# A graph layer in three sweeps: the split x kept in HBM, roots by logarithm and exponential, FFN rows turned by DMA

**Profile.** The page is one execution under the profiler, slowest core; times in us unless marked ns, Lnnn a source line. Parts: engine busy times, 40 slices in busy tenths (PEclk is TensorE's granted clock), DMA queues, the critical chain, the costliest instruction groups (busy, mean ns, idle before and its releaser), DMA issues.

```text
span 3325.0 us, 75443 instructions
## 1 busy us (share of the span) xinstructions
PE 2701.8 (81%) x18500; PEld 2030.0 (61%) x18500; DVE 2621.3 (79%) x8528; ACT 1839.6 (55%) x4816; POOL 2139.6 (64%) x1646
## 2 busy tenths in 40 slices
PE   5588888888877777777777771459999999999998
PEld 1466666666666666666666661236766667766666
DVE  7588888888589999999999996756666666666664
ACT  0466666666578898898889882003233322233221
POOL 1577777777688888888888871015555555555552
PEclk6799999999888888898889895559999999999999
DMA  8744444444356656566566653001111111111110
GB/s 245 63 103 98 103 104 96 103 102 98 78 117 143 141 135 147 134 140 144 134 147 136 139 125 64 0 13 41 49 49 48 51 49 46 49 48 49 51 50 32
DMA packets 192194, 304.64 MB, mean 92 GB/s; under 512 B 60461, under 2 KB 138606, under 8 KB 191998
## 3 DMA queue, kind: packets, MB, share of 16 engines
q0 software_dynamic: 106624, 128.86, 20.4%
q1 hardware_dynamic: 60126, 161.65, 16.3%
q10 hardware_dynamic: 25376, 13.31, 2.3%
HBM read 200.04 MB, written 103.85 MB: 91 GB/s over the span
## 4 chain that ended last, share of the span: by engine, by line
PE 39%; DVE 26%; issue 17%; ACT 6%; DMA 5%; DVEq 3%; POOL 2%; ACTq 1%; POOLq 0%; SPq 0%
PE bank L1399 37%; DVE area L1106 4%; DVE area L1126 3%; DVE area L1143 2%; DMA area<-in_L_gnn_embed_table,area 2%; DVE area L1179 2%; DVE area L1133 2%; DMA area<-in_node_type,area 2%; ACT area L809 1%; DVE area L943 1%; ACT area L799 1%; PE bank L1618 1%; DVEq L449 1%; ACT area L723 1%; DMA slot_tab<-area 1%
## 5 line engine op out<-in xcount | busy, mean ns | idle before, releaser
L618 POOL DMA_INDIRECT area<-agg_tab,area x392 | 632.8, 1614 | 121.5 <-issue 103.7
L823 ACT ACTIVATE area<-bank,b_c 128x512 f32<-128x512 f32 x392 | 269.6, 688 | 721.8 <-PE bank L1399 720.6
L651 POOL DMA_INDIRECT area<-layer_out,area x196 | 208.5, 1064 | 501.9 <-issue 284.7
L1399 PE MATMUL bank<-area,w_s 128*128 128x512 bf16 x2352 | 519.5, 381 | 7.0 <-issue 4.4
L1399 PE MATMUL bank<-w_s,area 128*128 128x256 bf16 x4704 | 521.4, 273 | 0.0
L1399 PE MATMUL bank<-g_f,area 128*128 128x256 f32 (+1 forms) x784 | 271.7, 507 | 289.5 <-DVE area L1106 289.5
L1399 PEld LDWEIGHTS bank<-w_s,area 128*128 128x128 bf16 x4704 | 460.3, 98 | 52.9
L1399 PEld LDWEIGHTS bank<-area,w_s 128*128 128x128 bf16 x2352 | 230.9, 98 | 277.6 <-issue 12.8
L1399 PE MATMUL bank<-area 128*128 128x256 f32 (+5 forms) x1678 | 337.3, 319 | 71.2 <-DVE area L901 29.1
L1399 PEld LDWEIGHTS bank<-g_f,area 128*128 128x128 f32 (+1 forms) x784 | 187.8, 251 | 336.8 <-issue 229.9
L1399 PEld LDWEIGHTS bank<-area 128*128 128x128 f32 (+3 forms) x1678 | 247.5, 167 | 144.8 <-issue 65.4
(11 more groups left out here) (293 smaller groups left out, 6040.0 us busy)
## 6 DMA issues: line engine op xcount, KB each, us to landing
area<-in_x SPq DMA_DIRECT2D x194, 512.0 KB, 4.1
layer_out<-area SPq DMA_DIRECT2D x97, 512.0 KB
agg_tab<-area ACTq DMA_DIRECT2D x1, 12800.0 KB, 59.8
area<-agg_tab,area POOLq DMA_INDIRECT x392, 4.7
area<-layer_out,area POOLq DMA_INDIRECT x196, 2.8
area<-row_tab,area POOLq DMA_INDIRECT x196, 2.4
layer_out<-area POOLq DMA_INDIRECT x196, 2.4
area<-in_edge_attr SPq DMA_DIRECT2D x1, 2744.0 KB
```

The source lines that it names most:

```text
L618: g.indirect_dma_start(x_r[:, k, j], None, agg_tab, bass.IndirectOffsetOnAxis(ap=idx_b[:, k, j:j + 1], axis=0), bounds_check=TABLE - 1, co ...
L651: g.indirect_dma_start(g_r[:, k, j], None, out, bass.IndirectOffsetOnAxis(ap=row_c[:, k, j:j + 1], axis=0), bounds_check=N - 1, oob_is_err ...
L823: sc.activation(h_f[:, m % 4], psum[2 + m % 4][:], ACT.Gelu_apprx_tanh, bias=b1_c[:, m:m + 1]).then_inc(h_act, 1)
L1399: return t_.matmul(o, lhs, rhs, start=first, stop=last)
```

**Starting point.**

- time, median of 3 runs: 3325.18 us (3324.78 to 3325.89)
- profiled execution, its own time: 3326.94 us, span 3325.0 us
- busy in the span: PE 2701.8, VectorE 2621.3, GpSimd 2139.6, ScalarE 1839.6 us
- DMA, 1400 to 2000 us (second sweep): 81.74 MB, 136 GB/s; the queue of gathers 31.3% of the 16 engines, the plain queue of loads and stores 28.4%
- a 512 KB load of x there, issue to landing: 4.2 us

**Computes.**

```python
xn = _layernorm(x)
# graph part: agg = segment_sum(embed[type][src] * (edge_feats @ W_dist + b) * cut, dst)
gnn = concat([xn, agg], 1) @ W_comb + b_comb
# linear attention over all rows, 4 heads of 32, 4 memory columns
q, k, v = split(rmsnorm(xn, g_pre) @ w_qkv)
q = softmax(q, over the 32 of a head) * SCALE
k = softmax(concat([mem_k, k]), over all rows)
ctx = einsum("bhdn,bhen->bhde", k, concat([mem_v, v]))
mix = rmsnorm(einsum(ctx, q) @ w_out + b_out, g_out) + xn
x1 = x + gnn + mix
# the better half of the rows, by a learned weight, goes through an FFN
x2 = _layernorm(x1)
w = x2 @ wr + br;  sel = the 24,999 rows of largest w
ffn = x2;  ffn[sel] += w[sel] * (gelu(x2[sel] @ w1 + b1) @ w2 + b2)
out = x1 + ffn
```

**Modification.** The first sweep stores each split block to a new table in HBM, and its ring of split buffers grows from two to four. The second sweep loads the split block, so that the normalising pass on ScalarE, the turn on TensorE, the split's copies on ScalarE and its subtractions on VectorE go. As the stored block is scaled by both roots, the output projection is multiplied by the reciprocal of the second root while it is added to x, and the exponential of q takes no scale. The row numbers for the gathers come by a small DMA in place of a VectorE copy, and the gathers are issued two before and two after GpSimd's scaling of q.

All inverse roots, GpSimd powers before, are exp(-0.5 ln v) on ScalarE with one Newton step of three VectorE operations; the activation tables are loaded by hand. In the second sweep VectorE's operations are put in another order, the mixing products use two pairs of banks in turn, and some small copies are done once for four blocks.

In the third sweep the normalised rows are split before they are turned, and both halves are turned by one DMA per block from SBUF to SBUF. Its pieces lie side by side, so that TensorE reads them in four runs of 128 columns.

The diff, cut to its core:

```diff
+        def split_block(s):
+
+            return xs_tab[bass.ds(s.n, 1)].rearrange("o p f -> p (o f)")
+                b = s - 4
+                if b.within(NB):
+                    wait(sp, xlo_ready, b.n + 1)
+                    sp.dma_start(split_block(b), xs_a[:, b.ring(4)].rearrange("p h k f -> p (h k f)")).then_inc(xs_stored[b.ring(4)], 16)
...
             sp.wait_ge(stage_a_done, 1)
+            for k in range(4):
+                sp.wait_ge(xs_stored[k], 16 * len(range(k, NB, 4)))
...
             def traffic_b(s):
                 ld, st = s + 3, s - 6
                 if ld.within(NB):
                     wait(sp, u_ready, (ld - 3).n)
                     sp.dma_start(x_r[0:rows_of(ld), ld.ring(4)], x_block(x_d, ld)).then_inc(xb_in[ld.ring(4)], 16)
+                    sp.dma_start(idx_b[:, ld.ring(4)], agg_row[:, bass.ds(ld.n * J, J)]).then_inc(xb_in[ld.ring(4)], 16)
+                    sp.dma_start(xs_b[:, ld.ring(4)].rearrange("p h k f -> p (h k f)"), split_block(ld)).then_inc(xsb_in[ld.ring(4)], 16)
                 if st.within(NB):
                     wait(sp, o_ready, (st + 1).n)
                     sp.dma_start(x_block(out, st), o_b[0:rows_of(st), st.ring(2)]).then_inc(o_stored[st.ring(2)], 16)
...
+
+            def turn_c(s):
+                if s.within(NC):
+                    k = s.ring(2)
+                    wait(sp, chi_ready, s.n + 1)
+                    wait(sp, clo_ready, s.n + 1)
+                    wait(sp, h_ps, (s - 1).of(FK, 1))
+                    sp.dma_start(xs_c[:, k], rows_s[:, k].rearrange("p h j c -> p (h j c)"), transpose=True).then_inc(xt_c[k], 16)
+
+            for n in range(NC):
+                turn_c(Step(None, n))
...
-                nxt = s + 2
-                if nxt.ring(2) == 0 and nxt.within(NB):
-                    k = nxt.ring(4) // 2
-                    wait(pool, pow_in_ready, nxt.of(1, 2) + 1)
-                    g.tensor_tensor(pow_out[:, k], pow_in[:, k], half_neg[:].rearrange("p (a b) -> p a b", a=2), ALU.pow).then_inc(pow_ready, 1)
...
-            def step_b(s):
+            def gather_b(s, js):
                 if s.within(NB):
                     k = s.ring(4)
-
-                    wait(pool, xn_ready, s.n + 1)
-                    wait(pool, idx_ready, s.n + 1)
-                    for j in range(J):
+                    if js[0] == 0:
+                        wait(pool, xb_in[k], s.of(32, 4) + 32)
+                    for j in js:
                         g.indirect_dma_start(x_r[:, k, j], None, agg_tab, bass.IndirectOffsetOnAxis(ap=idx_b[:, k, j:j + 1], axis=0),
                                              bounds_check=TABLE - 1, compute_op=ALU.add).then_inc(ag_in[k], 16)
+
+            def step_b(s):
+                gather_b(s, (0, 1))
                 t = s - 1
                 if t.within(NB):
                     n, k = rows_of(t), t.ring(2)
                     wait(pool, q_sums, 2 * t.n + 2)
                     qv = q_e[0:n, k].rearrange("p (h d) -> p h d", d=DH)
                     g.tensor_tensor(qv, qv, q_inv[0:n, k].unsqueeze(2).to_broadcast([n, 16, DH]), ALU.mult).then_inc(q_scaled, 1)
-                t = s - 3
-                if t.within(NB + 2):
-
-                    k = (t + 1).ring(2)
...
 
...
             def step_a(s):
+                q = s + 1
+                if q.ring(2) == 0 and q.within(NB):
+                    k = q.ring(4) // 2
+                    wait(act, pow_in_ready, q.of(1, 2) + 1)
+                    sc.activation(log_a[:, k], pow_in[:, k], ACT.Ln).then_inc(log_ready, 1)
...
             def step_b(s):
+                t = s - 4
+                if t.within(NB + 2):
+                    kt = (t + 1).ring(2)
+                    wait(act, powb_in_ready, t.n + 1)
+                    sc.activation(log_b[:, kt], powb_in[:, kt], ACT.Ln).then_inc(logb_ready, 1)
+                    wait(act, logb_ready, t.n + 1)
+                    sc.activation(seed_b[:, kt], log_b[:, kt], ACT.Exp, scale=-0.5).then_inc(seedb_ready, 1)
                 b = s - 3
                 if b.within(NB):
                     n = rows_of(b)
                     wait(act, qt_ps, b.n + 1)
                     wait(act, mix_ready, (b - 1).n)
                     sc.copy(q_t[:, b.ring(2)].rearrange("p (j r) -> p j r", j=J)[:, :, 0:n], psum[3][:].rearrange("p (j r) -> p j r", j=J)[:, :, 0:n]).then_inc(qt_ready, 1)
-                if s.within(NB):
-                    n = rows_of(s)
-                    wait(act, xbt_ready, s.n + 1)
-                    wait(act, comb_ready, (s - 1).n)
-                    for k in range(2):
-                        ins = sc.copy(xs_b[:, s.ring(2), 0, k].rearrange("p (j r) -> p j r", j=J)[:, :, 0:n],
-                                      psum[k][:].rearrange("p (j r) -> p j r", j=J)[:, :, 0:n])
-                    ins.then_inc(bhi_ready, 1)
-                b = s + 1
-                if b.within(NB):
-
+                b = s - 1
+                if b.within(NB):
                     n, k = rows_of(b), b.ring(2)
-                    wait(act, xb_in[b.ring(4)], b.of(16, 4) + 16)
-                    wait(act, xbt_ready, (b - 1).n)
+                    wait(act, qmax_step, 2 * b.n + 2)
+                    sc.activation(q_e[0:n, k], q_e[0:n, k], ACT.Exp).then_inc(q_exp, 1)
...
+                        ins = sc.activation(var_junk[0:n, b.ring(2), j], x1[0:n, b.ring(4), j], ACT.Square, scale=-float(C), bias=x1_sum[0:n, b.ring(4), j:j + 1],
                                             accum_out=varsum[0:n, b.ring(4), j:j + 1])
...
                 if b.within(NC):
-                    wait(act, ct_ready, b.n + 1)
-                    wait(act, h_ps, (b - 1).of(FK, 1))
-                    for k in range(2):
-                        ins = sc.copy(xs_c[:, b.ring(2), 0, k], psum[k][:])
-                    ins.then_inc(chi_ready, 1)
+                    wait(act, ln_ready, b.n + 1)
+                    wait(act, xt_c[b.ring(2)], b.of(16, 2))
+                    sc.copy(rows_s[:, b.ring(2), 0], ln_c[:, b.ring(2)]).then_inc(chi_ready, 1)
 
...
             def step_b(s):
-                b = s + 2
-                if b.within(NB):
-                    k = b.ring(4)
-                    wait(dve, ag_in[k], b.of(16 * J, 4))
-                    v.tensor_copy(idx_b[:, k], agg_row[:, bass.ds(b.n * J, J)]).then_inc(idx_ready, 1)
...
-                    for h in range(2):
-                        sv = slice(2 * h, 2 * h + 2)
-                        ins = v.tensor_tensor(s_b[0:n, b.ring(4), sv], psum[4 + h][0:n, :].rearrange("p (j c) -> p j c", j=2), x_r[0:n, b.ring(4), sv], ALU.add)
-                    ins.then_inc(u_ready, 1)
...
-                    def part(t):
-                        return t.rearrange("p (j r) -> p j r", j=J)[:, :, 0:n]
-                    for k in range(2):
-                        ins = v.tensor_tensor(part(xs_b[:, s.ring(2), 1, k]), part(psum[k][:]), part(xs_b[:, s.ring(2), 0, k]), ALU.subtract)
-                    ins.then_inc(blo_ready, 1)
                 b = s - 1
                 if b.within(NB):
                     n, k = rows_of(b), b.ring(2)
@@ -1134,17 +1116,20 @@
                     wait(dve, qmax_step, 2 * b.n + 1)
                     wait(dve, qt_ps, (b - 1).n)
                     v.tensor_tensor(q_e[0:n, k].rearrange("p (h d) -> p h d", d=DH), q4, q_max[0:n, k].unsqueeze(2).to_broadcast([n, 16, DH]), ALU.subtract).then_inc(qmax_step, 1)
...
+                b = s - 2
+                if b.within(NB):
+
                     n = rows_of(b)
-                    wait(dve, mix_used, b.n + 1, apart=True)
+                    wait(dve, comb_ready, b.n + 1)
+                    wait(dve, ag_in[b.ring(4)], b.of(16 * J, 4) + 16 * J)
                     for j in range(J):
-                        row = x1[0:n, b.ring(4), j]
-                        ins = v.tensor_tensor_reduce(row, row, s_b[0:n, b.ring(4), j], 1.0, 0.0, ALU.add, ALU.add, ln_b[0:n, b.ring(2), 1, j:j + 1])
-                    ins.then_inc(x1_ready, 1)
-                    wait(dve, x1_ready, b.n + 1)
-                    v.tensor_scalar(ln_b[:, b.ring(2), 0], ln_b[:, b.ring(2), 1], -1.0 / C, None, ALU.mult).then_inc(mean_ready, 1)
-                    weigh(b, (0,))
+                        refine(s - 4, j)
+                        ins = v.scalar_tensor_tensor(s_b[0:n, b.ring(4), j], psum[4 + j // 2][0:n, j % 2 * C:(j % 2 + 1) * C], rms[0:n, bass.ds(b.n * J + j, 1)],
+                                                     x_r[0:n, b.ring(4), j], ALU.mult, ALU.add)
+                    ins.then_inc(u_ready, 1)
+                else:
+                    for j in range(3):
+                        refine(s - 4, j)
...
                     v.reciprocal(q_inv[0:n, k], q_sum[0:n, k]).then_inc(q_sums, 1)
                 b = s - 4
                 if b.within(NB):
-                    weigh(b, (1,))
+
+                    n = rows_of(b)
+                    wait(dve, newtonb_step, b.of(3, 1) + 3)
```

(128 more changed lines are left out.)

133 lines of the change are left out of this document (47 added, 86 removed).

**Estimate beforehand.** The prediction took VectorE to bound the second sweep and TensorE the third. From 3325 us it took 150 for the second sweep and 30 for the third, giving 3145 us, between 3060 and 3240.

**Outcome.** The edit saved 6.3% of the run time.

| | before | after |
|---|---|---|
| time, median | 3324.98 us | 3116.21 us (3112.83 to 3116.83, 4 runs) |
| profiled execution, its span | 3325.0 us | 3113.9 us |

The ratio is 0.937, 95% interval 0.9354 to 0.9386: 209 us faster. The forecast was 3145 us, between 3060 and 3240.

The account below looks back on a forecast made before the run.

Parts of the forecast that it names:

- The forecast of the second sweep (9.6 us a block, 150 us saved): Second sweep, bound by VectorE: a block falls from 11.1 to 9.6 us, so 98 blocks save about 150 us.
- The two subtractions of the low half: Second sweep, VectorE: the low-half subtraction goes, 65.5 us in the 600 us stretch, 1.2 us a block.
- Small copies: Second sweep, VectorE: some small copies go, about 0.5 us a block.
- The three Newton operations: Second sweep, VectorE: these and a four-part addition in place of two cost about 1.0 us a block back.
- The wait behind GpSimd: Second sweep, VectorE: a 999 ns four-element operation was read as waiting behind GpSimd; the new order saves 0.8 us a block.
- GpSimd, ScalarE and the DMA engines: Second sweep, per block: GpSimd needs 7.4 us plus about 1 between gathers, ScalarE drops two passes, DMA rises from 6.9 to about 8.5.
- The third sweep (30 us): FFN, TensorE busy throughout: eight transposes, 1.04 us a block, leave 49 blocks, 51 us; only 30 us taken off.
- The slack of about 5 us: Third sweep: the turning DMA has about 5 us from subtraction to next multiplication; a plain 512 KB load lands in 4.2.
- The first sweep (no change within 20 us): First sweep: gains a store, and a logarithm and exponential replace the power; no change within 20 us.
- The rival: Third sweep: turning DMA takes 12.6 us, TensorE waits 7.6 us in 49 blocks, kernel about 3496 us; slower overall given 0.09.

**Why the prediction was right, and which terms were off.**

**Main cause.** The second sweep is bound by VectorE, and the change takes 1.7 us of each block's work off it: 573.14 busy us in 600 held 54 blocks before, 572.35 held 64 after. The sweep fell by 171 of the 211 us by which the two traces differ. Before, the busy share alone says that VectorE is the bound. For the kernel after, runs show it: with the load of the split x left out, which takes the DMA share from 0.90 to 0.71, the time stayed (3113.46 against 3116.21 us); with a pair of subtractions like those removed put back on VectorE, and two small operations taken out, 0.97 us more a block, it rose by 92 us, 95 expected from the work.

**The forecast of the second sweep (9.6 us a block, 150 us saved).** The block fell from 11.05 to 9.30 us, 171 us saved. Each term of VectorE's work was near. The two subtractions of the low half are gone, 1.28 us a block by the run that put such a pair back; the forecast had 1.2, as it shared 65.5 us of 51 full blocks out over 54. An operation on four elements a partition went from 999 to 165 ns, the 0.8 us forecast. Small copies, now done once for four blocks, give 0.55, about 0.5 forecast. The three Newton operations (0.16 us each), and the addition of the attention's part to x in four scaled pieces (1.81 us a block) in place of two plain ones (1.29), cost 1.0, as forecast. Together this is 1.67 us, the measured difference. The sum was a little too careful in both of its parts: in a stretch of 600 us VectorE's work came to 8.94 us a block where 9.1 was forecast, and it is free for 0.43 us where 0.5 was allowed. One reading was loose: the 208 gathers from which the forecast took its 54 blocks are 52, as the gathers end before that window does; the 54 stand in VectorE's groups there, and the 11.1 us hold by the spacing of the gathers. GpSimd's 493.94 us is 493.93 in its row.

**The wait behind GpSimd.** The forecast read the 999 ns of that four-element operation as waiting behind an operation of GpSimd. The trace of the kernel before shows which: the scaling of q.

```profile
1600.41 1.04 POOL L625 TENSOR_TENSOR area<-area 128x512 f32<-128x512 f32 x1 [0.50 <-DVE area L1154]
1600.46 1.02 DVE L1165 TENSOR_SCALAR area<-area 128x4 f32<-128x4 f32 x1
```

Both end within 0.03 us of each other. In the new order the operation takes 165 ns. With the powers put back on GpSimd, another VectorE operation of four elements, 159 ns in the kernel after, meets the scaling of q and takes 1501 ns on average; in one place it took 0.65 us and ended 0.04 us after GpSimd's product. The Trainium skill's page "GPSIMD Engine Reference", section "Key points", says that GpSimd shares its SBUF interfaces with VectorE and contends with VectorE instructions in a 2-port mode or with two SBUF inputs. By that rule, the trace agrees that the two engines hold each other up, with 159 ns apart and 1501 beside; the operation has one SBUF input, and no run here shows whether it ran in a 2-port mode. A gather of GpSimd did not hold it: in the kernel after, the operation took 0.16 us while one ran.

**GpSimd, ScalarE and the DMA engines.** The forecast put GpSimd at 8.4 us a block and the DMA engines at 8.5, both behind VectorE. That held: GpSimd has 8.36 with its gaps between gathers, and the DMA engines, 90% busy, 8.4. With the powers of the second sweep back on GpSimd the kernel took 3199.54 us, 83 more: GpSimd then had no idle time but the gaps between gathers, and VectorE, held up beside it, was busy for 577.79 of 600 us. So without the root's move off GpSimd some 125 of the 209 us would have been left. ScalarE was nearly as full before: 540.06 us in 54 blocks, 10.0 us a block, and 7.1 after. A block of 9.30 us needed its relief too; that is an estimate from these busy times, and no run put its passes back.

**The third sweep (30 us).** The forecast took off 51 us, as eight transposes of 1.04 us leave TensorE in each of 49 blocks, and gave 21 back for the DMA that turns the rows in their place. The mechanism was right and the size too high: with the third sweep turned on TensorE again the kernel took 16 us more. The step that failed is the estimate of what the 1.04 us leave. A block falls from 21.72 us to 20.84 at best, 0.88, a little less than the transposes' length. The turn takes 5.5 us from the subtraction's end to the multiplication, so that most blocks come every 21.1 us, 0.25 over the best. And the first two blocks come later: the first multiplication by 3.3 us, the second block by another 5.2 (23.17 us after the first, 17.99 before). The slack of about 5 us between a block's subtraction and its multiplication was read rightly; the fill of the pipeline, where there is no earlier block to hide behind, was left out of the sum.

**The first sweep (no change within 20 us).** It became 16.6 us shorter, within that bound. VectorE's waits for the gathered embeddings, 33.2 us in 550 us of the sweep before, are gone after, and the powers that stood between GpSimd's gathers, one of 3.0 us in two blocks there, are gone too. That one caused the other was not tried in a run of its own, so these 16.6 us stay without a shown cause.

**The rival.** The forecast's worst case gave the turning DMA three times a plain load, 12.6 us, and the kernel 3496 us; the turn takes 5.5.

**What to carry to other kernels.**

Where one engine is busy for 95% of a sweep, price a change by that engine's microseconds per block, and then look at the second engine in line: here GpSimd's powers, left where they were, would have taken back 83 of the 209 us. A transfer may replace work on the bound engine even when it takes the DMA engines to 90% of the time; but where it feeds the next block directly, compare its whole time with the slack between blocks, and add the first blocks, which have no slack.

**What the runs showed of the hardware.**

An engine's loop program can reach an edge. Two operations of 128x8 added to each block of VectorE's loop, 0.16 us of work each, cost 134 us: at 20 turns of the loop VectorE waited 4.29 to 5.58 us for nothing that another engine did, and the instruction queue moved 136 packets in the run instead of 35. The kernel after, with 0.4 us at a turn, is less than two operations a block below this edge. That the program's length and not its place decides is not shown; with a pair of subtractions put in and two small operations taken out the packets stayed at 35. The Trainium skill's page "Runtime: NRT & Kernel Launch", section "Instruction fetch mechanics", says that a taken branch whose target is outside the window of pages held makes the sequencer fetch the page before it goes on; by that rule, the trace agrees, with the packets and the waits at the loop's turn. An experiment that adds instructions to a loop should be read with the instruction queue's packets beside it, or it charges the fetch to the work.
